# A change in the order of the first loads and transposes of an eight-core layer kernel

**Profile.** The page is one execution under the profiler, slowest core; times in us unless marked ns, Lnnn a source line. Parts: engine busy times, 40 slices in busy tenths (PEclk is TensorE's granted clock), DMA queues, the critical chain, the costliest instruction groups (busy, mean ns, idle before and its releaser), DMA issues.

```text
span 953.4 us, 16572 instructions; the slowest of 8 cores (950.0 to 953.4 us)
## 1 busy us (share of the span) xinstructions
PE 819.2 (86%) x5165; PEld 440.8 (46%) x5256; DVE 380.7 (40%) x655; ACT 606.2 (64%) x1284; POOL 136.5 (14%) x108
## 2 busy tenths in 40 slices
PE   0036798999999999999999999999999999998956
PEld 0022534454545555454545454555545454544544
DVE  2102112444454453635344445445363534243632
ACT  0008678777777677767677777767776767677100
POOL 2000001212121212111021212121211102021320
PEclk9996789999999999999999999999999999999987
DMA  9963030304050412214050505041221403020211
GB/s 181 175 113 78 12 111 18 105 13 155 12 156 12 133 35 92 64 48 119 13 155 12 155 13 156 12 133 34 93 64 50 118 12 111 13 89 2 89 45 44
DMA packets 48562, 72.51 MB, mean 76 GB/s; under 512 B 36192, under 2 KB 37472, under 8 KB 43744
## 3 DMA queue, kind: packets, MB, share of 16 engines
q1 hardware_dynamic: 46432, 64.28, 23.1%
q0 software_dynamic: 2048, 7.17, 4.8%
HBM read 49.26 MB, written 16.78 MB: 69 GB/s over the span
## 4 chain that ended last, share of the span: by engine, by line
PE 70%; DVE 10%; issue 7%; ACT 6%; SPq 3%; DMA 3%; POOL 0%; DVEq 0%; ACTq 0%; POOLq 0%
PE ps_m L432 12%; PE ps_m L551 12%; PE ps_x L417 11%; PE ps_o L454 10%; PE ps_o L452 9%; PE ps_m L520 6%; ACT s_E L913 4%; SPq L321 3%; DMA s_h1T<-s_h1tok 2%; DVE s_lm L777 2%; PE ps_m L504 2%; PE ps_m L486 2%; DVE s_bnst L710 2%; DVE s_x L751 2%; DVE s_win L783 2%
## 5 line engine op out<-in xcount | busy, mean ns | idle before, releaser
L913 ACT ACTIVATE s_E<-ps_x 128x1024 bf16<-128x1024 f32 x512 | 521.0, 1023 | 208.5 <-PE ps_x L419 206.4
L454 PE MATMUL ps_o<-s_E,s_vs 128*128 128x512 bf16 x512 | 194.0, 379 | 6.4 <-issue 4.7
L452 PE MATMUL ps_o<-s_E,s_vs 128*128 128x512 bf16 x450 | 171.4, 381 | 0.5 <-DVE s_x L751 0.5
L551 PE MATMUL ps_m<-s_h,s_wwt 128*128 128x256 bf16 x1024 | 131.0, 275 | 7.7 <-ACT s_qn L971 7.7
L432 PE MATMUL ps_m<-s_wv,s_h1T 128*128 128x512 bf16 x483 | 118.6, 384 | 3.3 <-issue 2.2
L504 PE MATMUL ps_m<-s_h1T,s_wk 128*128 128x256 bf16 x512 | 65.4, 284 | 63.2 <-DMA s_h1T<-s_h1tok 63.2
L551 PEld LDWEIGHTS ps_m<-s_h,s_wwt 128*128 128x128 bf16 x1024 | 100.0, 99 | 36.1 <-issue 13.8
L417 PE MATMUL ps_x<-s_qn,s_ks 64*128 64x512 bf16 x256 | 98.7, 386 | 16.1 <-ACT s_E L913 14.6
L417 PE MATMUL ps_x<-s_qn,s_kn 64*128 64x512 bf16 x256 | 101.1, 395 | 7.4 <-ACT s_E L913 6.4
L913 ACT ACTIVATION_READ_ACCUMULATOR s_E<-ps_x 128x1 f32 x512 | 102.6, 200 | 0.0
L419 PE MATMUL ps_x<-s_qn,s_ks 64*128 64x512 bf16 x256 | 101.3, 396 | 0.0
(11 more groups left out here) (96 smaller groups left out, 780.1 us busy)
## 6 DMA issues: line engine op xcount, KB each, us to landing
s_xtok<-xn SPq DMA_DIRECT2D x32, 512.0 KB, 6.2
s_x<-xt SPq DMA_DIRECT2D x16, 1024.0 KB, 6.6
y<-s_x SPq DMA_DIRECT2D x16, 1024.0 KB, 4.6
s_ks<-s_kn SPq DMA_DIRECT2D x32, 128.0 KB, 2.4
s_wv<-wv POOLq DMA_DIRECT2D x1, 2048.0 KB, 35.4
s_wwt<-wwt POOLq DMA_DIRECT2D x1, 2048.0 KB, 55.1
s_wk<-wk POOLq DMA_DIRECT2D x1, 1024.0 KB, 17.6
s_x<-wpn SPq DMA_DIRECT2D x1, 1024.0 KB, 17.3
```

The costliest lines, as they stand in the source:

```text
L452: e.matmul(ps_o[:, 0:512], w, et[:, 0:512], start=(i % 16 == 0), stop=(i % 16 == 15))
L454: e.matmul(ps_o[:, 512:1024], w, et[:, 512:1024], start=(i % 16 == 0), stop=(i % 16 == 15)).then_inc(p_o, 1)
L551: e.matmul(out[:, o * 256:(o + 1) * 256], wwt[:, w0:w0 + 128], h2[:, d * 256:(d + 1) * 256], start=(d == 0), stop=False)
L913: e.activation(etile(g), ps_x[g % 2][:], AF.Exp, bias=0.0, scale=SCALE, accum_out=spart[b % 2][:, i:i + 1]).then_inc(a_e, 1)
```

**Timings so far.**

| what | us |
|---|---|
| time, median of 3 runs (954.03 to 954.56) | 954.37 |
| profiled execution: time / span of its slowest core | 954.89 / 953.4 |
| TensorE busy with matmuls in the span | 819.2 (86%) |
| ScalarE busy / VectorE busy | 606.2 (64%) / 380.7 (40%) |
| spans of the eight cores | 950.0 to 953.4 |
| first token loads issued / waited for | 1.05 / until 7.76 |
| last of block 0's normalization begins / ends | 11.59 / 13.1 |
| block 1's tokens: loads issued / statistics on VectorE | 12.48 / from 44.31 to 48.2 |
| first matmul of the keys | 63.22 |
| gate preparation, its matmuls (L578) begin | 108.55 |

**Reference program.**

```python
def layer(x, Mq, Mk, Mv, W, Wp, bp, sim, temp, Wd, Wu):      # x: 16 x 2048 x 1024
    h = layernorm(x)
    q, k, v = heads(h @ Mq), heads(h @ Mk), heads(h @ Mv)    # 8 heads, k: 64, v: 128
    s = einsum("bhik,bhjk->bhij", q, k) / 8                  # attention inside one sequence
    x = x + merge(einsum("bhij,bhjv->bhiv", softmax(s, axis=2), v))
    h = layernorm(x)
    scale = exp(minimum(temp, log(100)))
    lw = softmax(l2norm(h @ Wp.T + bp) @ l2norm(sim, 0) * scale)   # 4 experts
    gate = where(arange(4) == argmax(lw), lw, 0)
    return x + h @ W.T + sum(gate[e] * (h @ Wd[e].T) @ Wu[e].T for e in range(4))
```

**Modification.** It reorders the loads. On SyncE, block 0's transposes come directly after its tokens; block 1's tokens come behind them; the loads of the gate's tables (`load_prep`, `wpn` last) move behind block 1's transposes and block 2's tokens. On GpSimd, `wv` waits until block 0's transposes have landed, and `wpd` with all that follows it until block 1's have. On VectorE, `prep_start` (which needs `simx` and `tempw`) moves from ahead of the loop into t=0, behind `keys(t, 1)`. The loop on SyncE then begins at t=1.

```diff
+            def load_prep():
+                e.dma_start(simx[:], dr["simx"].ap()).then_inc(W["simx"], 16)
+                e.dma_start(tmpt[:, 0:1], dr["tempw"].ap()).then_inc(W["tempw"], 16)
+                e.dma_start(cst[:], dr["cst"].ap()).then_inc(W["cst"], 16)
+                e.dma_start(bcol, dr["bcol"].ap()).then_inc(W["bcol"], 16)
+                e.dma_start(brow32, dr["brow"].ap()).then_inc(W["brow"], 16)
+                e.dma_start(wpn[:], dr["wpn"].ap()).then_inc(W["wpn"], 16)
+
             load_tokens(0)
-            e.dma_start(wpn[:], dr["wpn"].ap()).then_inc(W["wpn"], 16)
-            e.dma_start(simx[:], dr["simx"].ap()).then_inc(W["simx"], 16)
-            e.dma_start(brow32, dr["brow"].ap()).then_inc(W["brow"], 16)
-            e.dma_start(bcol, dr["bcol"].ap()).then_inc(W["bcol"], 16)
-            e.dma_start(tmpt[:, 0:1], dr["tempw"].ap()).then_inc(W["tempw"], 16)
-            e.dma_start(cst[:], dr["cst"].ap()).then_inc(W["cst"], 16)
-            for t in range(-1, NBLK + 2):
+            transpose_h1(0)
+            load_tokens(1)
+            swap_k(-1)
+            transpose_h1(1)
+            load_tokens(2)
+            load_prep()
+            swap_k(0)
+            for t in range(1, NBLK + 2):
                 load_tokens(t + 2)
                 load_residual(t - 1)
                 transpose_h1(t + 1)
...
             e.dma_start(wk[:], dr["wk"].ap()).then_inc(W["wk"], 16)
             e.dma_start(wq[:], dr["wq"].ap()).then_inc(W["wq"], 16)
+            e.wait_ge(h_tr[0], 32)
             e.dma_start(wv[:], dr["wv"].ap()).then_inc(W["wv"], 16)
+            e.wait_ge(h_tr[1], 32)
             e.dma_start(wpd[:, :, 0:271],
...
             first_apply(0, 0)
             first_apply(0, 1)
-            prep_start()
             for t in range(-1, NBLK + 2):
...
                 if t == 0:
+                    prep_start()
                     prep_scale()
                     prep_weights()
```

**Effect.** Run time went down by 3.2%.

The changed kernel takes 924.05 us (median of 4 runs, 924.01 to 924.41). The ratio to the kernel before is 0.9684, with a 95% interval of 0.9665 to 0.9703: 30.3 us faster (954.37 - 924.05), inside the range of the prediction and 2 us from the 922 us that it forecast.

What follows compares the result with a forecast made beforehand. The prediction took the start to bound the kernel, TensorE idle until 63.22 us behind block 0's held transposes. Keys 39 us earlier, less 7 us before the scores, gave 954.4 - 32, about 922 us; range 914 to 932 us, 8 times in 10.

Steps and rivals of the forecast that it cites:

- The weights of the keys and queries are in by about 20 us: At the start: wk and wq in by about 20 us, since wq landed 23.8 us after issue while sharing the engines.
- the keys begin some 39 us earlier: TensorE's start, at 63.22 us before: block 0's transposes land by about 24 us, so the keys begin 39 us earlier.
- The start is bounded by a hold at issue: Block 0's transposes on SyncE: held 27.57 us at issue until table cst lands, then 21.69 us more to land.
- I put this at 7 us more: Keys to first scores, 10.4 us before: grows 7 us through block 1's tokens and statistics; scores begin near 41 us.
- The way it could have been slower: Block 1's tokens beside wv take 32 us from issue to statistics: scores near 78 us, about 959 us in all.
- The late wpd: Load of wpd for the gate's preparation: issued about 50 us, 44.5 us to landing, in at 95 us, before 108.55 us.
- the steady stages are untouched: Behind the start: no change in the steady state, where two transposes need only 2.62 us of issue.

**Why the prediction was right.**

It forecast 922 us, and the kernel took 924.05 us where it had taken 954.37. The main cause: before the change the transposes of the first block, about half a megabyte that everything waits for, shared the DMA engines with loads that write some 9 MB (all weights, wpn and block 1's tokens), of which only the 2 MB of the keys' and queries' weights were needed yet. TensorE got its first matmul at 63.2 us; holding the other weights back until the transposes were in, and moving the tables and the next tokens behind them, brought it to 23.8 us. Holding the large weights back alone gave some 22.6 us, SyncE's new order alone 8.4.

- *The weights of the keys and queries are in by about 20 us, the transposes by about 24 us, and the keys begin some 39 us earlier.* Right: 21.7 us (2.27 + 19.4), 23.8 us, 39.4 us. This sum did not use the reading of the hold that comes next.
- *The start is bounded by a hold at issue, until the last small table lands.* The hold is what the chain of the kernel before shows, but the tables are not the main cause of the late transposes. With only SyncE's order changed the first transpose's hold was 1.85 us, the second was held 20 us with no table ahead of it, and the transposes were in only at 56.1 us: 947.67 us, a gain of 8.4. With only the large weights held back, and all tables still in front, the transposes were in at 32.5 us and the kernel took about 933.4 us, a gain of 22.6. So the bytes in flight carry most of it. The two gains add up to 31.0 us, about the whole (30.3), but the steps behind them do not: a swap of the keys beside the values' weights, wv, appears only when the weights are held back. That the hold lasts until the last table lands is false: with the weights held back the first transpose was let go 1.6 us before the last table landed. What ends the hold was not found.
- *"I put this at 7 us more", for block 1's tokens and their statistics in front of the copies of the keys.* The size was close, 8.3 us, by luck: nearly all of it has another cause. The statistics did stand in front of the copies, but the last copy began only 0.8 us later behind the keys' matmuls than before. The loss was the swap of the keys, two DMAs of 128 KB: 10.8 us beside wv, and 7.8 us of it on the path (scores at 42.52; the queries were copied at 34.59, and 0.15 us later the scores could have begun). The other 0.5 us is that the queries were ready that much later; TensorE had waited 1.09 us for that copy of the keys before it began them. With wv issued only behind the swap, the swap was in within 3 us of the issue of its second half, the scores began 6.5 us earlier, and the kernel took 919.93 us where the kernel before took 956.09.
- *The way it could have been slower: block 1's tokens crawl beside wv, the scores begin near 78 us.* It did not happen: the tokens were issued at 21.64 us, 2.45 us ahead of wv (24.09), and their statistics began 4.9 us after their issue. With wv held back until the swap, so that no weights ran beside the tokens, it was no less, 5.4 us. The danger is real all the same: with all weights in flight from the start it was 22.0 us. That the order of tokens and wv kept it off is likely, but no run changed that order alone.
- *The late wpd is in at 95 us, still before the gate's preparation at 108.55 us.* This compares a new time with an old one. The preparation moves forward with the keys, to 77.68 us, and wpd's first use came at 85.8 us, on VectorE; at 95 us it would have kept VectorE waiting some 9 us. Luck kept that off: wpd was in at 58.5 us, issued at 44.5 us and 14.0 us on its way, not 44.5 us as in the kernel before.
- *Behind the start, the steady stages are untouched.* Right: from the gate's preparation to the end of the span it was 844.9 us before (953.4 - 108.55) and 844.8 us after (922.5 - 77.68). A start that is 31 us shorter made the whole kernel 31 us shorter, which fits a TensorE that is busy nine tenths or more of nearly every later slice of the page.

How such sharing works is not in the rows. The Trainium skill, in "DMA: Bandwidth & Descriptors", section "Queues, rings and completion order", says that each DMA engine takes turns between the queues that have work for it, one packet at a time. By that rule a small transfer is slowed wherever another queue is full, whatever its place in its own queue. The traces agree in that: from the first transpose's turn to the landing of both it took 42.4 us (1.85 + 40.59) at the front of their own queue beside the full other one, 18.1 us behind the tables with the large weights held back, and about 10 us (13.49 to 23.8) with both changes. They also show something that the rule does not say: beside full weights the transposes came in 0.2 us after the last of the weights (56.1 against 55.9 us), and the swap 0.7 us after wv (42.2 against 41.5 us). Why the small transfers came in last of all stays open.

Open as well: which of the two waits on GpSimd matters more.

**What to carry to other kernels.**

Until the first matmul, order loads by what the first matmul needs, across all queues: a place at the front of one queue is worth little while another queue fills the same DMA engines. Let each bulk load wait for the landing of the small transfers of the critical chain, down to the last one (here the key swap, not the transpose), and look at what the bulk load then runs beside. A long issue row and a long landing row of one transfer are one wait: judge them by their sum, and test a reading of what ends a hold in a second kernel before believing a coincidence of times.

**What the runs showed of the hardware.**

Small transfers paid dearly in this crowd. With SyncE's new order in both kernels, block 0's transposes needed about 10 us from their turn to landing with the large weights held back and 42.4 us beside them. Two 128 KB copies between partitions took 10.8 to 11.4 us beside wv, against a median of 2.4 us per copy over the kernel.

While TensorE waited for the swap, its granted clock fell. From the windows of the changed kernel (us; busy time and instructions of TensorE, its weight loads, VectorE, ScalarE and GpSimd; granted clock, DMA share, GB/s):

```profile
24.00:34.00 10.00, 8.83 (x64) 6.76 (x62) 4.06 (x8) 0.58 (x1) 0.53 (x1) 1.00 1.05 203
34.00:44.00 10.00, 1.04 (x4) 0.16 (x4) 1.54 (x2) 1.76 (x4) 0.00 (x0) 0.68 1.01 194
44.00:54.00 10.00, 5.97 (x20) 1.33 (x20) 2.89 (x6) 10.00 (x21) 3.02 (x5) 0.50 0.98 255
```

After the 8.60 us wait the scores began at 0.50, the level of 1.2 GHz, with 0.58 us for a matmul that took 0.37 us at the start of the scores before. The wait only brought the fall forward: the kernel before began its scores at full clock and was at 0.61 on average from 80 to 100 us, and with wv behind the swap the scores began at 0.37 us a matmul and the window from 44 to 54 us was at 0.50 as well. It cost almost nothing: ScalarE is busy all of the last window shown, and from the first scores to the gate's preparation it was 34.9 us before (108.55 - 73.66) and 35.2 us after (77.68 - 42.52).
